# Distances of table ids computed once on 18 partitions and broadcast from DRAM, alpha masked on GpSimd

**Profiler page.** One profiled execution on the slowest core, in us unless ns is written; L12 is line 12 of the kernel. 1 busy time (PEld: TensorE's weight loads), 2 busy tenths in 40 slices (PEclk: granted clock), 3 DMA queues, 4 the chain that ended last, 5 costly groups with the idle time before them and its releaser, 6 DMA issues.

```text
span 208.1 us, 4026 instructions
## 1 busy us (share of the span) xinstructions
PE 178.5 (86%) x1640; PEld 115.3 (55%) x1640; DVE 151.6 (73%) x175; ACT 89.1 (43%) x189; POOL 115.7 (56%) x117
## 2 busy tenths in 40 slices
PE   0284695899994988497999999999999999999993
PEld 0142352356552744144667767676777767767792
DVE  2496399835866579899987879879879879896030
ACT  3681889449898174121323323233313322323221
POOL 6777778877877877777777777777700000000000
PEclk9999699599998599889999999999999999999999
DMA  4999577493979993539888496498491000000000
GB/s 102 378 253 286 124 274 252 109 209 89 273 242 292 322 273 78 202 121 268 247 270 187 172 318 162 170 318 235 132 295 39 0 0 3 0 3 0 0 3 2
DMA packets 11062, 34.88 MB, mean 168 GB/s; under 512 B 2916, under 2 KB 4964, under 8 KB 7876
## 3 DMA queue, kind: packets, MB, share of 16 engines
q1 hardware_dynamic: 7424, 33.69, 53.3%
q0 software_dynamic: 3584, 0.92, 4.4%
q10 hardware_dynamic: 36, 0.01, 0.0%
HBM read 34.60 MB, written 0.01 MB: 166 GB/s over the span
## 4 chain that ended last, share of the span: by engine, by line
PE 51%; DVE 1%; ACT 0%; issue 0%
PE z_banks L881 16%; PE shared L919 12%; PE shared L909 9%; PE shared L905 3%; PE turned L863 2%; PE shared L962 2%; PE shared L929 1%; PE turned L851 1%; PE turned L864 1%; PE turned L951 1%; PE turned L867 1%; DVE ring L471 1%; PE turned L868 1%; PE turned L939 0%; DVE h L531 0%; ACT alpha_slot L670 0%
## 5 line engine op out<-in xcount | busy, mean ns | idle before, releaser
L360 POOL DMA_INDIRECT emb<-in_tbl,ids_all x112 | 114.3, 1020 | 35.0 <-issue 33.8
L471 DVE TENSOR_TENSOR ring<-ring,turned 128x2048 f32<-128x2048 f32 x40 | 89.3, 2281 | 5.5 <-issue 5.3
L761 PE MATMUL z_banks<-ring,small_parts 125*96 125x512 bf16 x164 | 48.0, 428 | 18.5 <-DVE ring L404 12.1
L881 PE MATMUL z_banks<-ring,m_all 128*32 128x256 f32 x640 | 44.2, 395 | 3.9 <-DVE ring L471 3.9
L404 DVE TENSOR_SCALAR ring<-ring,const 125x1024 bf16<-125x1024 f16 x82 | 35.6, 490 | 7.6 <-PE z_banks L761 6.9
L761 PEld LDWEIGHTS z_banks<-ring,small_parts 125*96 125x96 bf16 x164 | 19.8, 133 | 37.2 <-DVE small_parts L392 10.0
L881 PEld LDWEIGHTS z_banks<-ring,m_all 128*32 128x32 f32 x640 | 17.0, 111 | 20.5 <-DVE ring L471 6.1
L572 ACT ACTIVATE looked_t<-z_banks 96x512 bf16<-96x512 f32 x36 | 21.2, 591 | 12.8 <-PE z_banks L761 12.5
L919 PE MATMUL shared<-h,w 128*128 128x256 f32 x112 | 26.5, 381 | 0.0
L542 ACT ACTIVATE ring<-ids_raw,const 128x1024 f16<-128x1024 int16 x18 | 20.6, 1144 | 7.3 <-DMA ids_raw<-in_small_ids 7.2
L660 ACT ACTIVATE h<-shared,vectors 128x256 f32<-128x256 f32 x28 | 11.7, 471 | 27.1 <-PE shared L909 27.1
(11 more groups left out here) (78 smaller groups left out, 178.9 us busy)
## 6 DMA issues: line engine op xcount, KB each, us to landing
ring<-in_x SPq DMA_DIRECT2D x24, 1024.0 KB, 5.8
ids_raw<-in_small_ids SPq DMA_DIRECT2D x18, 256.0 KB, 5.4
emb<-in_tbl,ids_all POOLq DMA_INDIRECT x112
const<-in_consts SPq DMA_DIRECT2D x1, 852.0 KB, 9.1
ring<-in_dense SPq DMA_DIRECT2D x1, 768.0 KB, 11.9
ring<-in_small SPq DMA_DIRECT2D x1, 576.0 KB, 5.2
ring<-in_weights SPq DMA_DIRECT2D x1, 512.0 KB, 12.9
w<-in_weights SPq DMA_DIRECT2D x1, 512.0 KB, 7.6
```

The costliest lines, as they stand in the source:

```text
L360: pool.indirect_dma_start(emb[:, c, D * s:D * (s + 1)], None, tables[s], bass.IndirectOffsetOnAxis(ids_all[:, c, s:s + 1], 0)).then_inc(ga ...
L471: nc.vector.tensor_tensor(product_of(t, s), x, emb_slots[s].unsqueeze(1).broadcast_to([P, HALF, TB]), ALU.mult).then_inc(prod_ready, 1)
L761: last = mm(z_ps[part][0:2 * PARTS * D, :], small_parts[:, at:at + 2].rearrange("p i j d -> p (i j d)"), hot[0:ROWS, n % NHOT, 512 * part: ...
L881: last = mm(z_ps[i][32 * q:32 * (q + 1), 0:TB], m_all[:, s, n], x[:, n], start=s == A0, stop=s == C0, tile_position=(0, 32 * q))
```

**Old kernel.**

| what | before |
|---|---|
| median of 3 runs | 208.09 us |
| profiled execution, own time | 209.89 us |
| profiled execution, span | 208.1 us |
| PE, DVE, ACT, POOL busy | 178.5, 151.6, 89.1, 115.7 us |
| first look-up matmul of round 0 | at 8.87 us |
| first product (VectorE, tile 0) | at 78.42 us |
| Abs activations of the ids (L542), ACT | 18 of 1144 ns, 20.6 us |
| masking of alpha and w (L423, L427), DVE | 0.60 + 3.02 us |
| low first-layer weights (L446), DVE | 1.22 us |
| one-hot compares (L404), DVE | 82 of 490 ns, 35.6 us |
| PE busy between 100 and 180 us | 80 of 80 us |

**Reference program.**

```python
# B=2048 rows, 16 tables of 1000 to 125000 rows, 16 columns each
e = stack([tbl_i[ids[:, i]] for i in range(16)], axis=1)         # (B, 16, 16)
A  = repeat(x0, 16, axis=1)                                      # x0: (B, 39, 16)
Bm = repeat(e, 39, axis=2).reshape(B, 16 * 39, 16)
z  = einsum('bnh,bnd,nk,khd,kd->bkh', A, Bm, alpha, w, hv)       # (B, 16, 16)
h  = concat([z.reshape(B, 256), dense_ctx], axis=1)              # 256 + 16 columns
h  = maximum(h @ W_top1 + b_top1, 0)                             # 272 -> 512
h  = maximum(h @ W_top2 + b_top2, 0)                             # 512 -> 256
y  = h @ W_top3                                                  # 256 -> 1
```

**Modification.** Loads. Early constants come first, then the raw ids of all 18 rounds as 18 rows (one row on each of 18 partitions). ScalarE makes all distances in one Abs activation of 18 x 1024, a DMA stores them to a tensor in DRAM, and rounds 2 to 17 load their distances from there, replicated to 128 partitions, into eight buffers of float16. Only rounds 0 and 1 load raw ids replicated, and have an Abs activation of their own. A load into a used buffer waits for the one-hots of the round eight before, no longer for ScalarE. The ids for the gathers come after the ids of round 0, the vectors and the masks behind the store of the distances, sel after the loads of rounds 2 to 7.

Work. GpSimd multiplies w and alpha with their masks after the first eight gathers, and makes the low part of the first-layer weights ahead of the gathers of tile 2; both were on VectorE. The low part of the dense input moves from round 6 to round 8, the split of the first-layer weights from round 13 to round 11. Semaphores and buffers that belong to this are left out of the diff.

```diff
@@ -57,21 +57,19 @@
 NR = len(ROUNDS)
 HOTS_BEFORE = [sum(CHUNKS_OF[i] for _, i in ROUNDS[:r]) for r in range(NR + 1)]
-AHEAD = 3
-CUT_ROUND, DENSE_ROUND, W_ROUND, W1_ROUND = 5, 6, 6, 13
+DENSE_ROUND, W_ROUND, W1_ROUND = 8, 6, 11
 M_ROUND, MC_ROUND, E_ROUND = W_ROUND + 3, W_ROUND + 5, 12
-NRAW = 4
+NRAW = 2
+NIDS = 8
 X_ROUND = 9
-NIDS = 4
 NHOT = 8
 MASK_STEP = 2
 FIRST_STEP = MASK_STEP + 2
 SECOND_STEP = FIRST_STEP + 2
 THIRD_STEP = SECOND_STEP + 2
-CUT_STEP = THIRD_STEP + 4
-DENSE_STEP = CUT_STEP + 1
-WEIGHTS_STEP = DENSE_STEP + 2
+DENSE_STEP = THIRD_STEP + 1
+WEIGHTS_STEP = DENSE_STEP + 1
 DENSE_K = 6 * D
 VECTORS = {"w3": N2 // P, "b1": N1 // P, "b2": N2 // P, "hv": 2, "w": 2 * D, "alpha": FP // 8 * K}
@@ -113,6 +111,8 @@
     rows = {n: np.add.outer(float(n) * np.arange(P), np.arange(n)).astype(np.float32) + 0.5 for n in set(CHUNKS_OF)}
     middle = np.broadcast_to(np.array([-(ROWS * 2 * n - 1) / 2 for n in (4, 5)], np.float32), (P, 2))
+    of_round = np.zeros((P, 1), np.float32)
+    of_round[0:NR, 0] = [-(TABLE_ROWS[i] - 1) / 2 for _, i in ROUNDS]
     sign = np.ones((P, 2), np.float32)
     sign[D:2 * D, 0] = -1.0
     sign[:, 1] = 0.0
...
@@ -218,7 +219,15 @@
         alpha_cut = words(7, 0, n_cut).rearrange("p (i g k d) -> p i g k d", i=2, g=G, k=K)
         w_diag = words(7, n_cut, 2 * P).rearrange("p (z a b) -> p z a b", z=2, a=8)
         alpha_by_slot = words(7, n_cut + 2 * P, 3 * 2 * P).rearrange("p (q n) -> p q n", q=3)
-        ids_b = words(9, 0, NIDS * HB // 2).bitcast(F16).rearrange("p (r n) -> p r n", r=NIDS)
+        ids_ring = words(9, 0, NIDS // 2 * HB // 2).bitcast(F16).rearrange("p (r n) -> p r n", r=NIDS // 2)
+
+        def ids_b(r):
+
+            k = r % NIDS
+            return ids_more[:, k] if k < NIDS // 2 else ids_ring[:, k - NIDS // 2]
+
+        id_rows = words(6, n_chunks * D, HB // 2)[0:NR].bitcast(I16)
+        id_distances = words(7, n_cut + 2 * P + 3 * 2 * P, HB // 2)[0:NR].bitcast(F16)
         hot = words(10, 0, NHOT * HB // 2).bitcast(BF16).rearrange("p (i n) -> p i n", n=HB)
         w1z = words(12, 0, 2 * N1).rearrange("p (z n) -> p z n", z=2)
         w1d_raw = words(12, 2 * N1, N1)[0:DENSE_K]
...
@@ -317,25 +334,35 @@
                     x_loaded[g % XRING], 16)
             def fetch_ids(r):
-                if r >= NRAW:
-
-                    sp.wait_ge(ids_cut, r - NRAW + 1)
-                sp.dma_start(ids_raw[:, r % NRAW], small_ids[r:r + 1].broadcast_to([P, HB])).then_inc(ids_loaded[r % NRAW], 16)
-
-            sp.dma_start(ids_all[:].rearrange("p c s -> p (c s)"), ids).then_inc(ids_here, 16)
-            first = first_chunk[SMALL[FIRST_SPLIT]] * D
-            sp.dma_start(small_in[:, 0:first], small_tables[:, 0:first]).then_inc(table_loaded, 16)
+                if r >= NIDS:
+
+                    sp.wait_ge(hot_ready, HOTS_BEFORE[r - NIDS + 1])
+                sp.dma_start(ids_b(r), distances[r:r + 1].broadcast_to([P, HB])).then_inc(ids_loaded[r % NIDS], 16)
+
             sp.dma_start(const[:, 0:n_early], consts[:, 0:n_early]).then_inc(const_loaded, 16)
-            fetch_ids(0)
-            sp.dma_start(small_in[:, first:], small_tables[:, first:]).then_inc(tables_loaded, 16)
-            for r in range(1, NRAW):
+            sp.dma_start(id_rows, small_ids).then_inc(rows_loaded, 16)
+            for r in range(NRAW):
+                sp.dma_start(ids_b(NIDS - NRAW + r).bitcast(I16), small_ids[r:r + 1].broadcast_to([P, HB])).then_inc(raw_loaded[r], 16)
+                if r == 0:
+                    first = first_chunk[SMALL[FIRST_SPLIT]] * D
+                    sp.dma_start(small_in[:, 0:first], small_tables[:, 0:first]).then_inc(table_loaded, 16)
+                    sp.dma_start(ids_all[:].rearrange("p c s -> p (c s)"), ids).then_inc(ids_here, 16)
+                    sp.dma_start(small_in[:, first:], small_tables[:, first:]).then_inc(tables_loaded, 16)
+            sp.wait_ge(rows_folded, 1)
+            sp.dma_start(distances, id_distances).then_inc(distances_kept, 16)
+            sp.dma_start(vectors[:], vectors_in).then_inc(vectors_loaded, 16)
+            sp.dma_start(const[:, n_early:n_sel], consts[:, n_early:n_sel]).then_inc(late_loaded, 16)
+            sp.wait_ge(distances_kept, 16)
+            for r in range(NRAW, NIDS - NRAW):
                 fetch_ids(r)
-            sp.dma_start(const[:, n_early:], consts[:, n_early:]).then_inc(late_loaded, 16)
-            sp.dma_start(vectors[:], vectors_in).then_inc(vectors_loaded, 16)
+            sp.wait_ge(ids_cut, NRAW)
+            for r in range(NIDS - NRAW, NIDS):
+                fetch_ids(r)
             sp.dma_start(dense_raw, dense_in).then_inc(dense_loaded, 16)
+            sp.dma_start(const[:, n_sel:], consts[:, n_sel:]).then_inc(sel_loaded, 16)
             sp.dma_start(w1z.rearrange("p z n -> p (z n)"), weights_in[:, 0:2 * N1]).then_inc(weights_loaded, 16)
             sp.dma_start(w1d_raw, w1d_in).then_inc(w1d_loaded, 16)
-            for r in range(NRAW, NR):
+            for r in range(NIDS, NR):
                 fetch_ids(r)
                 if r >= X_ROUND and r % 2 == X_ROUND % 2:
                     load((r - X_ROUND) // 2)
@@ -347,6 +374,24 @@
         @block.gpsimd
         def _(pool):
+            def cut_alpha():
+
+                pool.wait_ge(late_loaded, 16)
+                pool.wait_ge(vectors_loaded, 16)
+                for z in range(2):
+                    nc.gpsimd.tensor_tensor(
+                        w_diag[:, z], w_rows[:, z].unsqueeze(1).broadcast_to([P, 8, D]),
+                        block_mask.unsqueeze(2).broadcast_to([P, 8, D]), ALU.mult).then_inc(alpha_cut_done, 1)
+                for side, mask in enumerate((below, above)):
+                    nc.gpsimd.tensor_tensor(
+                        alpha_cut[:, side], alpha_rows[:].unsqueeze(3).broadcast_to([P, G, K, D]),
+                        mask.unsqueeze(2).broadcast_to([P, G, K, D]), ALU.mult).then_inc(alpha_cut_done, 1)
+
+            def w1z_low():
+
+                pool.wait_ge(split_act, 2)
+                nc.gpsimd.tensor_tensor(w1z_lo[:], w1z, w1z_hi[:].bitcast(F32), ALU.subtract).then_inc(w1z_split, 1)
+
             nc.gpsimd.memset(m_all[:], 0.0).then_inc(cleared, 1)
             pool.wait_ge(ids_here, 16)
             for t in range(NT):
@@ -355,6 +400,10 @@
                     if k:
                         pool.wait_ge(gathered[p][chunk], 16 * len(GATHERS[chunk]) * BT * k)
+                    if t == 0 and chunk == 1:
+                        cut_alpha()
+                    if t == 2 and chunk == 0:
+                        w1z_low()
                     for s in GATHERS[chunk]:
                         for c in range(BT * t, BT * (t + 1)):
                             pool.indirect_dma_start(
@@ -395,13 +444,16 @@
                 chunks = CHUNKS_OF[ROUNDS[r][1]]
-                dve.wait_ge(ids_cut, r + 1)
+                if r < NRAW:
+                    dve.wait_ge(ids_cut, r + 1)
+                else:
+                    dve.wait_ge(ids_loaded[r % NIDS], 16 * (r // NIDS + (r % NIDS >= NRAW)))
                 for chunk in range(first, min(last, chunks)):
                     n = HOTS_BEFORE[r] + chunk
                     if n >= NHOT:
                         dve.wait_ge(hot_used, n - NHOT + 1)
-                    nc.vector.tensor_scalar(hot[0:ROWS, n % NHOT], ids_b[0:ROWS, r % NIDS],
+                    nc.vector.tensor_scalar(hot[0:ROWS, n % NHOT], ids_b(r)[0:ROWS],
                                             row_of[chunks][0:ROWS, chunk:chunk + 1], None,
                                             ALU.is_equal).then_inc(hot_ready, 1)
@@ -415,20 +467,6 @@
                     in_upper[:, n * half:n * (half + 1), i:i + 1].bitcast(I32).broadcast_to([P, n, D]),
                     shared[r % 2][:, 0].rearrange("p (c i d) -> p c i d", i=2, d=D)[:, :, 1]).then_inc(looked_ready, 1)
-            def cut_alpha():
-
-                dve.wait_ge(late_loaded, 16)
-                dve.wait_ge(vectors_loaded, 16)
-                for z in range(2):
-                    step(nc.vector.tensor_tensor(
-                        w_diag[:, z], w_rows[:, z].unsqueeze(1).broadcast_to([P, 8, D]),
-                        block_mask.unsqueeze(2).broadcast_to([P, 8, D]), ALU.mult))
-                for side, mask in enumerate((below, above)):
-                    step(nc.vector.tensor_tensor(
-                        alpha_cut[:, side], alpha_rows[:].unsqueeze(3).broadcast_to([P, G, K, D]),
-                        mask.unsqueeze(2).broadcast_to([P, G, K, D]), ALU.mult))
-                assert done[0] == CUT_STEP
-
             def dense_low():
                 dve.wait_ge(dense_high, 1)
@@ -442,8 +480,6 @@
                 step(nc.vector.scalar_tensor_tensor(w1d[0:2 * D], w1d_raw[0:2 * D], sign[0:2 * D, 1:2],
                                                     w1d[0:2 * D].bitcast(F32), ALU.mult, ALU.add))
-                dve.wait_ge(split_act, 2)
```

(57 more changed lines are left out.)

**Outcome.** Run time went up by 1.2%.

The changed kernel takes 209.69 us (median of 5 runs, 209.63 to 210.84) against 208.09 us (now 5 runs, 206.13 to 209.83) before; the ratio is 1.0117, with a 95% interval of 1.0067 to 1.0168: slower, by about 1.2%. The profiled execution took 210.84 us with a span of 209.0 us, 0.9 us more than the span before.

The account below looks back on a forecast made before the run. Up to the first product at 78.4 us no engine was taken as full, TensorE's in-order work carrying the look-up loop; gains of 9.9 us less 2 made near 8 us, giving 200 us, between 194 and 206.

Parts of the forecast that it names:

- the rounds give up near 8 us: 18 look-up rounds before the first product: gains of 9.9 us less 2, reaching the end whole unless a new wait appears.
- 4 for the ids: Look-up rounds: removing the 4.2 us in which ScalarE, then TensorE, waited for a round's replicated ids gains about 4 us.
- 2.4 for the masks: Look-up rounds: alpha's masking on VectorE held the next one-hots and idled TensorE 2.35 us; removing it gains about 2.4 us.
- 1.5 for the low weights: Before the spread: low first-layer weights held up the embeddings' low part, a 2.8 us wait; about 1.5 us gained.
- 2 for ScalarE and the clock: Look-up rounds: ScalarE loses 16 activations, mostly off the path; with fewer idle stretches at a low clock, 2 us gained.
- less 2 for the reload and late masks: Costs: DRAM store and reload before round 2, about 1 us unhidden; GpSimd's masking perhaps late for round 6, about 1 us.
- the gathers have room: Last gather ends at 151 us, wanted at 168.6; 8 us earlier and 8 us of new GpSimd work would still fit.
- The way to the other side: Slow, late GpSimd masks stall alpha matmuls over 8 us; gathers over 10 us later miss last tiles: 211 us; slower, chance 0.08.

**Why the prediction was wrong.**

**What set the time.** Late gathers: they made TensorE wait 5.41 us for the embeddings of tile 6, and that ate what the look-ups gained. The change made the 18 look-up rounds 7.1 us shorter in the two traces (first product at 71.31 us for 78.42), 0.8 us of it were lost again in the first two tiles, and TensorE came to the embeddings of tile 6 6.3 us earlier (147.40 for 153.71). There it did two matmuls and then stood until 153.25 us, because the last gather of that tile, which had started at 132.72 us before the change, now started at 145.18 us and released TensorE 8.03 us later, behind the last loads of x. From its coming to the end of the wait 5.85 of the 6.3 us were gone, and the clock, granted at 0.50 behind it, made the next eight matmuls cost 3.08 us instead of 1.73, another 1.35. 6.31 less 5.85 less 1.35 is -0.9 us, which is the 0.9 us by which the span of the traces grew (209.0 for 208.1 us). That the gathers are the cause is shown by runs: with 16 of the 112 gathers left out and everything else of the change kept, the kernel took 203.72 us; with the masks and low weights back on VectorE and the ids of the gathers loaded first, so that only the new path of the distances, the moved rounds and the rest of the load order were left, 199.29 us (0.954 of before). With the masks and low weights back but the ids late, the last gather of tile 6 started 3.9 us later than in that run, TensorE waited 4.82 us at the same place, and the kernel took 206.97 us.

**The forecast that the rounds give up near 8 us** (4 for the ids, 2.4 for the masks, 1.5 for the low weights, 2 for ScalarE and the clock, less 2 for the reload and late masks) was near in its sum, 7.1 us, and that by luck: one part was far too small and another had the wrong sign. With the distances by way of DRAM, the moved rounds and the new order of the loads, but the masks and low weights on VectorE, the first product came at 67.21 and 67.62 us in two runs, some 11 us earlier; no run separates the three. No wait of VectorE for reloaded distances shows in these traces, so the 1 us put down for the reload did not appear. In the changed kernel TensorE waited 0.9 us for ScalarE's copies, 5.5 before. Of its 7.1 us, 4.6 were idle time of TensorE, and 2.5 came from matmuls that took 54.7 us for 57.1 at a mean granted clock of 0.93 for 0.89, near the 2 us put down.

**The forecast that taking the masks from VectorE gives 2.4 us, and the low weights 1.5,** had the wrong sign. With these two jobs back on VectorE the first product came 3.7 us earlier, not later. GpSimd took 4.67 us for two masks that VectorE did in 3.02, and VectorE's compares did not run on beside it: five took 7.30 us instead of 2.07, and TensorE waited 4.76 us for them. Five compares beside GpSimd's low weights took 4.16 us. The time spent by VectorE on its 3.6 us of masks came back as 5.2 us of stalled compares. The Trainium skill (GPSIMD Engine Reference, Specifications) says that GpSimd's SBUF interfaces are shared with VectorE, with contention beside VectorE instructions in a 2-port mode or with two SBUF inputs; this case's traces show the contention, with 7.30 for 2.07 us, and no run shows in which mode the compares ran. The same page of the Trainium skill (Engine selection) calls GpSimd about twice as slow for elementwise work with two inputs; here it was less, 4.67 for 3.02 us.

**The forecast that the gathers have room, so that 8 us earlier tiles and 8 us of new GpSimd work would still fit,** is the step that failed, in three ways. The delay was 12.5 us, though GpSimd's new work itself took the 8.0 us put down: the masks cost 5.6, the low weights 5.0 with a wait of 2.8 for ScalarE that was not foreseen, and 2.9 came because the ids of the gathers now stood behind other loads, which was read in the diff and not charged; the gathers themselves took 1.0 less. The room was counted to the end of the last gather's issue at 151 us, as if it landed at once. And it was looked for at the last tile only: there no load of x is left and a gather needs 2.32 us, while for tile 6 the last gather fell into the last two loads of x and needed 8.03. There the room from start to need had been 21.0 us; 12.5 us of delay and 6.3 us of earlier tiles left 2.2, and the landing went 5.8 us beyond them. With the x of tiles 6 and 7 cut to 64 KB a load, that wait went, one of 1.0 us came at tile 7, and the time was 206.73 us.

**The way to the other side** was named, gathers pushed back by over 10 us and late for the last tiles, and came true in that half alone: the alpha matmuls, the other half, followed the look-ups at 36.4 us without a wait for the masks, which took 1.5 times VectorE's time and not several times. Its price of 211 us was near the 209.69 measured; its chance of 0.08 was too low. The room of 17.6 us stood against 16 us of expected shifts, and so little left over should have weighed more.

What stays open: what holds the gather within the DMA engines for most of the 8.03 us. Cutting the loads of x short took the wait away, which shows that these loads cause it and not by which rule the engines order them.

**What to carry to other kernels.**

When a stage ahead of a loop gets shorter, look at every engine that works ahead of that loop on its own pace: its room shrinks by what the stage gains, and by any work that is put on it. Count the room to the landing and not to the issue, tile by tile, with what else the DMA engines do at that moment. And an engine that looks free beside VectorE isn't free if both contend; put the moved work beside VectorE's rows in the trace and see whether these stretch.

**What the hardware showed.**

- GpSimd's elementwise work with two inputs stopped float16 compares on VectorE nearly for its whole time: one compare took 5.26 us (median 0.48) while GpSimd masked for 5.6 us. The view of the compares' line in the changed kernel (durations in ns, min/median/max):

```profile
L456 DVE TENSOR_SCALAR ring<-ids_more,const x46: 467/479/5261, 8.3 to 70.7; 125x1024 bf16<-125x1024 f16 x46
L456 DVE TENSOR_SCALAR ring<-ring,const x36: 467/474/2571, 24.9 to 64.9; 125x1024 bf16<-125x1024 f16 x36
```

- It goes the other way too: a gather's issue on GpSimd, 0.94 us in the tiles, took 3.89 us beside VectorE's masks. In the tiles, where VectorE's products read one input from PSUM, most gathers kept their 0.94 us.
- A gather took 2.32 us from its start to the release with the DMA engines nearly idle (share 0.09), and 8.03 us when it started 1 us after the last 1024 KB load of x had been issued (at 144.1 us). Where one started 0.2 us ahead of the last load's issue (150.32 for 150.55 us, in the kernel before with GpSimd's masks and low weights alone), it released TensorE 4.5 us later, with the DMA engines still full. The Trainium skill (DMA: Bandwidth & Descriptors, Queues, rings and completion order) says that a DMA engine goes round between the queues that have work, packet by packet; by that alone a gather would be held up for a packet at each turn. The traces show 5.7 us more beside the loads than without them, and no run here shows the turns themselves. The same page of the Trainium skill (Anatomy of one DMA) gives a fixed cost of about 2.0 us for a DMA of this path; the 2.32 us measured here, 0.94 us of issue on GpSimd included, are near it.
